# Tied entries of an attention tile added back in four column pieces, each with its own group of transposes

## Chip, cores and metric

One NeuronCore of a Trainium2 chip runs the whole program. The metric is the device time of one execution in microseconds (us), the median of three runs. Times inside the program come from one profiled execution. Engines: PE is TensorE, DVE is VectorE, ACT is ScalarE, POOL is GpSimd, SP issues most DMAs.

## What is computed

The reference chains four graph layers with a layer norm and a residual around each; x is 2048 x 512. The change lies in the second, the diffusion layer, which builds a sparse attention matrix twice (two steps) and multiplies with it:

```python
for s in range(STEPS):                       # STEPS = 2
    logits = (Xa @ W1) @ W2 @ (Xa @ W3).T    # 2048 x 2048
    # sort each row, softmax, keep the largest until their sum reaches P_TOP = 0.9,
    # softmax again over what was kept
    A = softmax(masked logits)
    Xf = R @ Xf
    Xa = A @ Xa
    Z = Z + (Xf @ U1s[s] + Xa @ U2s[s])
```

The kernel does not sort. It looks for the threshold of each row by halving an interval, and shares out the rest among the entries tied at the threshold.

## The kernel before

`diffuse` runs once per step, over 16 tiles of 128 rows. In a tile, `probs` (128 x 2048, float32, three buffers) holds the exponentials. Each engine has its own instruction queue, written out turn by turn by `turns`; semaphores join them. In turn t, PE and ACT work on the product of tile t-1, DVE searches tile t, and ACT with POOL begin the search of tile t+1. What matters around the change:

- **The search on ACT and POOL.** For tile t+1, 4 halvings in the first step and 5 in the second. A halving is two ACT operations over 2048 columns, Sign (line 1207) and Relu (line 1210), and eleven POOL operations on 128 x 1 columns (lines 977 to 989), called the narrow chain here. The first six need only the Sign's semaphore or each other; line 982 waits for the Relu too. The last (989) releases the next Sign. In ACT's queue, the Signs and Relus stand between the copies of the transposed weights: halving 0, `keep_at(0)`, `keep_at(1)`, two copies for the other product (1236, and 1240 in the first step), Sign of halving 1, `keep_at(2)`, Relu of halving 1, `keep_at(3)`, halving 2, and so on.
- **The search on DVE.** The last halvings of tile t: 4 in the first step, 7 in the second. Each is a pass over 2048 columns with two SBUF inputs (line 1030) and three narrow operations. DVE starts when line 997 has counted the end of ACT's and POOL's search of the tile. In the first step, two of its four passes stand behind `split_low` (line 1026), which makes the low half of `keep_at(0)` and `keep_at(1)`. Then come `split_low` 2, the row maximum of tile t+2 (line 1018), `split_low` 3, and the cut: two more passes (1055, 1066) and line 1101, which leaves in `probs` all but the tied entries and in `spare` what is to be added back.
- **The sum.** POOL adds `spare` to `probs` (line 972), after the three operations that begin the search of tile t+1 (965 to 967) and before that tile's narrow chains.
- **The product on PE.** `turn_a(g)` transposes four 128 x 128 blocks of the weights (columns 512 g to 512 g + 511) into a PSUM bank; ACT's `keep_at(g)` copies it to SBUF; `multiply(g)` uses it. PE's order is `turn_a` 0 and 1, one matmul, `turn_a` 2, `multiply` 0, `turn_a` 3, `multiply` 1, the transposes of line 1336, `multiply` 2 and 3, then the products with U1 (1343) and U2 (1355). Before `turn_a(0)`, PE waits for the whole sum.

```python
if exists(t, -1):                                       # POOL, line 970
    pool.wait_ge(cut_done, t)
    pool.tensor_tensor(probs[(lane - 1) % 3], probs[(lane - 1) % 3], spare, ALU.add).then_inc(added, 1)
```

Of the kernel before, what the change touches and what calls it, by code (L numbers as in the profile page):

```python
# [19 lines left out]
ALU = mybir.AluOpType  # L20
# [9 lines left out]
BANK = 512  # L30
# [14 lines left out]
class Chain:  # L45
# [13 lines left out]
    def wait(self):  # L59
        self.eng.wait_ge(self.sem, self.base + self.n)  # L60
# [76 lines left out]
def halving(k):  # L137

    return math.exp(-SEARCH / 2 ** (k + 1))
# [680 lines left out]
def diffuse(nc, m, s, u1, u2, q_in, q_out, xa_rows, xf_rows, y_in, y_out):  # L820
# [19 lines left out]
    probs = [m.f32(136 + 8 * k, N) for k in range(3)]  # L840
    spare = m.f32(160, N)
# [28 lines left out]
    def of(lane, k):  # L870

        return state[:, lane, k:k + 1]
# [5 lines left out]
    with ExitStack() as ctx:  # L878
        def sem(name):
            return ctx.enter_context(nc.semaphore(f"E{s}_" + name))  # L880
# [5 lines left out]
        dve_chain, max_chain, fallback, cut_done, added = (sem("dve_chain"), sem("max_chain"), sem("fallback"), sem("cut_done"),  # L886
                                                           sem("added"))
# [24 lines left out]
        def passes(tile, k):  # L912

            return (tile - 1) * scalar_steps + k
# [5 lines left out]
        def exists(t, ahead):  # L920

            return not isinstance(t, int) or 0 <= t + ahead < NT

        @block.sync
        def _(sp):
            sp.wait_ge(q_landed[1], 16)
            sp.dma_start(u1_sb, u1.rearrange("(k p) n -> p k n", p=P)).then_inc(u_in, 16)
            sp.dma_start(u2_sb, u2.rearrange("(k p) n -> p k n", p=P)).then_inc(u_in, 16)

            def turn(t, lane, loads):  # L930
                if isinstance(t, int) and t == -1:
                    if not first_step:
                        sp.dma_start(xa, rows(xa_rows)).then_inc(xa_in, 16)
                        sp.dma_start(xf, xf_rows.rearrange("(t p) a f -> p t a f", p=P)).then_inc(xf_in, 16)
                    return
                if exists(t, -1):
                    if first_step:
                        sp.wait_ge(low_done, t)
                        sp.dma_start(xf_rows[tile_rows(t - 1), :, :], halves).then_inc(xf_stored, 16)
                        sp.wait_ge(xa_kept, t)  # L940
                        sp.dma_start(xa_rows[tile_rows(t - 1), :], xt).then_inc(xa_stored, 16)
                    else:
                        wait(sp, y_done, t - 1)
                        sp.dma_start(y_old, y_in[tile_rows(t - 1), :]).then_inc(y_landed, 16)
                    if first_step:
                        sp.wait_ge(qk_kept, t * 2)
                        sp.dma_start(queries_of(q_out, t - 1), q_stage).then_inc(q_stored, 16)
                    sp.wait_ge(y_done, t)
                    sp.dma_start(y_out[tile_rows(t - 1), :], zt).then_inc(y_stored, 16)
            turns(sp, turn)  # L950
            sp.wait_ge(y_stored, 16 * NT)
            if first_step:
                sp.wait_ge(q_stored, 16 * NT)
                sp.wait_ge(xa_stored, 16 * NT)
                sp.wait_ge(xf_stored, 16 * NT)

        @block.gpsimd
        def _(pool):
            def turn(t, lane, loads):
                nxt = (lane + 1) % 3  # L960
                if exists(t, 1):
                    tile0 = isinstance(t, int) and t == -1
                    chain = Chain(pool, pool_chain, 0 if tile0 else t * pool_links + 5)
                    pool.wait_ge(exp_done, t + 2)
                    chain.count(pool.tensor_tensor(of(nxt, TARGET), of(nxt, TOTAL), p_top, ALU.mult))
                    chain.count(pool.tensor_scalar(of(nxt, NEG_HI), of(nxt, TOTAL), 0.0, -1.0, ALU.mult, ALU.add))
                    chain.link(pool.tensor_scalar(of(nxt, NEG_CUT), of(nxt, TOTAL), 0.0, -halving(0), ALU.mult, ALU.add))
                    if not tile0:
                        pool.sem_inc(searched, 1)
                if exists(t, -1):  # L970
                    pool.wait_ge(cut_done, t)
                    pool.tensor_tensor(probs[(lane - 1) % 3], probs[(lane - 1) % 3], spare, ALU.add).then_inc(added, 1)  # L972
                if exists(t, 1):
                    for k in range(0 if tile0 else scalar_steps):

                        pool.wait_ge(half_passed, passes(t + 1, k + 1))
                        chain.link(pool.tensor_tensor(of(nxt, COUNTED), of(nxt, SIGNS), nodes, ALU.add))  # L977
                        chain.link(pool.tensor_tensor(of(nxt, COUNTED), of(nxt, COUNTED), of(nxt, NEG_CUT), ALU.mult))
                        chain.link(pool.tensor_tensor(of(nxt, COUNTED), of(nxt, COUNTED), half, ALU.mult))
                        chain.link(pool.tensor_tensor(of(nxt, COUNTED), of(nxt, COUNTED), of(nxt, TARGET), ALU.add))  # L980
                        pool.wait_ge(passed, passes(t + 1, k + 1))
                        chain.link(pool.tensor_tensor(of(nxt, LACK), of(nxt, COUNTED), of(nxt, RELUS), ALU.subtract))
                        pool.sem_inc(lacking, 1)
                        chain.count(pool.tensor_scalar(of(nxt, KEEP), of(nxt, LACK), 0.0, None, ALU.is_le))
                        chain.link(pool.tensor_scalar(of(nxt, LOWER), of(nxt, LACK), 0.0, None, ALU.is_gt))
                        chain.count(pool.tensor_tensor(of(nxt, KEEP), of(nxt, KEEP), of(nxt, NEG_HI), ALU.mult))
                        chain.link(pool.tensor_tensor(of(nxt, LOWER), of(nxt, LOWER), of(nxt, NEG_CUT), ALU.mult))
                        chain.link(pool.tensor_tensor(of(nxt, NEG_HI), of(nxt, KEEP), of(nxt, LOWER), ALU.add))
                        chain.link(pool.tensor_tensor(of(nxt, NEG_CUT), of(nxt, NEG_HI), ratios[:, k + 1:k + 2], ALU.mult))
                        if k + 1 < scalar_steps:  # L990
                            pool.sem_inc(searched, 1)  # L991
                        if k == 1 and first_step and exists(t, -1):
                            pool.wait_ge(high_done, t)
                            pool.tensor_tensor(halves[:, 1, :], xt, halves[:, 0, :], ALU.subtract).then_inc(low_done, 1)
                    chain.count(pool.tensor_tensor(of(nxt, HI), of(nxt, NEG_HI), minus_one, ALU.mult))
                    chain.link(pool.tensor_tensor(of(nxt, CUT), of(nxt, NEG_CUT), minus_one, ALU.mult))
                    pool.sem_inc(searched, 1)  # L997
                    assert chain.n == (5 if tile0 else pool_links)
                elif first_step and exists(t, -1):
                    pool.wait_ge(high_done, t)  # L1000
                    pool.tensor_tensor(halves[:, 1, :], xt, halves[:, 0, :], ALU.subtract).then_inc(low_done, 1)
                if exists(t, -1):
                    pool.wait_ge(z_kept, t)
                    if first_step:
                        pool.tensor_tensor(zt, zt, xa[:, t - 1, :], ALU.add).then_inc(y_done, 1)
                    else:
                        pool.wait_ge(y_landed, t * 16)
                        pool.tensor_tensor(zt, zt, y_old, ALU.add).then_inc(y_done, 1)
            pool.wait_ge(ready, 2)
            turns(pool, turn)  # L1010

        @block.vector
        def _(dve):
# [22 lines left out]
            def refine(t, lane):  # L1036
# [12 lines left out]
                if exists(t, 2):  # L1049
                    row_max(t + 2, (lane + 2) % 3)  # L1050
                split_low(t, 3)
                wait(dve, added, t)
                chain.wait()

                chain.count(dve.scalar_tensor_tensor(spare, e, hi, e, ALU.is_le, ALU.mult, accum_out=below))
# [213 lines left out]
        def _(pe):  # L1269
# [8 lines left out]
            def turn(t, lane, loads):  # L1278
# [11 lines left out]
                weights = probs[(lane - 1) % 3]  # L1290

                def turn_a(g):
                    if g >= 2:
                        pe.wait_ge(at_ready, (t - 1) * 4 + (g - 1))
                    for j in range(4):
                        block_of = slice((4 * g + j) * P, (4 * g + j + 1) * P)
                        last = pe.transpose(ps_t[g % 2][:, j * P:(j + 1) * P], weights[:, block_of], m.eye[:, :])  # L1297
                    last.then_inc(a_turned, 1)
# [19 lines left out]
                pe.matmul(ps_x, m.eye16[:, :], xf[:, t - 1, 0, :], start=False, stop=False)  # L1318
                if exists(t, 2):
                    make_logits(t + 2, (lane + 2) % 3, loads)  # L1320
                pe.wait_ge(added, t)
                wait(pe, xt_kept, (t - 1) * 2)
                if first_step:
                    wait(pe, qk_kept, (t - 1) * 2)
# [451 lines left out]
```

## Time and profile before

| | |
|---|---|
| three runs, us | 2943.9, 2938.4, 2938.98 (median 2938.98) |
| span of the profiled execution, us | 2940.3 |
| busy share of that span | PE 76%, DVE 62%, ACT 44%, POOL 35% |
| mean granted TensorE clock | 0.877 |

The span runs from the first to the last instruction of the profiled execution and is 1.3 us above the median of the runs; nothing outside it is shown. Four views are used. The page's list of costly groups gives busy time and the idle time before each group with what ended it. The timeline gives each instruction with its start and duration; an instruction that is held at its start by something other than a semaphore shows as a long one. No engine is busy throughout, so the chain of waits around a tile has to be followed.

### The profile page before, as it was taken

To read this page: it belongs to the slowest core of one execution; us is meant where nothing else is said; L and a number is where in the kernel's file an instruction comes from. 1 tells how busy PE (TensorE), PEld (TensorE's weight loads), DVE (VectorE), ACT (ScalarE), POOL (GpSimd) and SP (SyncE) were. 2 spreads that over 40 slices of the span, in tenths; PEclk is the share of its full clock that TensorE was granted. 3 is DMA by queue.
4 is the path that set the end of the run, shared out by engine and by line. 5 is a ranking of instruction groups with operands and counts; after the bars stand their busy time and mean duration, and the time that the engine had idled before them with its cause. 6 is when DMAs were issued, how large, how long until landed. Compare 5 with 4: busy or idle time off the path is not lost. (4 is left out here: it accounts for less than half of the span.)

```text
span 2940.3 us, 32223 instructions
## 1 busy us (share of the span) xinstructions
PE 2221.7 (76%) x8779; PEld 983.1 (33%) x8779; DVE 1825.3 (62%) x3161; ACT 1300.1 (44%) x1485; POOL 1040.4 (35%) x1869
## 2 busy tenths in 40 slices
PE   4969999886588888887847777756776731999599
PEld 2522222234144444443313333323333310444244
DVE  3159999724687777776398677798767736512211
ACT  2447777513355556664145545534554323510300
POOL 0011111121356555565156665646556322000300
PEclk9979999898589999888868888877988975999799
DMA  5220010021100000000210000000000032420000
GB/s 207 101 69 0 29 29 1 0 96 36 35 21 23 17 24 20 23 20 20 102 70 8 16 8 8 16 8 8 8 9 15 15 125 110 176 75 0 4 25 29
DMA packets 50979, 117.98 MB, mean 40 GB/s; under 512 B 4808, under 2 KB 9800, under 8 KB 46728
## 3 DMA queue, kind: packets, MB, share of 16 engines
q1 hardware_dynamic: 47984, 114.92, 10.8%
q10 hardware_dynamic: 2848, 1.58, 0.2%
q14 instruction: 112, 0.92, 0.1%
q8 instruction: 35, 0.57, 0.1%
HBM read 86.00 MB, written 30.47 MB: 40 GB/s over the span
## 5 line engine op out<-in xcount | busy, mean ns | idle before, releaser
L1030 DVE SCALAR_TENSOR_TENSOR scratch<-arena 128x2048 int8<-128x2048 f32 x185 | 493.5, 2667 | 177.8 <-POOLq L997 177.7
L1207 ACT ACTIVATE scratch<-arena 128x2048 int8<-128x2048 f32 x135 | 269.9, 1999 | 420.0 <-POOLq L991 233.9
L528 DVE SCALAR_TENSOR_TENSOR arena<-arena,scratch 128x1024 f32<-128x1024 f32 x256 | 312.7, 1284 | 38.1 <-ACT arena L505 38.1
L505 ACT ACTIVATE arena<-arena,scratch 128x1024 f32<-128x1024 f32 x256 | 273.1, 1138 | 94.2 <-PE banks L577 84.2
L1297 PE MATMUL banks<-eye,arena 128*128 128x128 f32 x512 | 113.9, 381 | 241.8 <-POOL arena L972 238.0
L1210 ACT ACTIVATE scratch<-arena 128x2048 int8<-128x2048 f32 x135 | 269.7, 1998 | 2.6
L571 PE MATMUL banks<-arena,scratch 128*64 128x512 f32 x1024 | 240.3, 608 | 33.1 <-DVE arena L528 26.4
L1309 PE MATMUL banks<-arena 128*128 128x512 f32 x512 | 235.6, 608 | 0.6 <-ACT arena L1236 0.4
L1317 PE MATMUL banks<-arena 128*128 128x512 f16 x1024 | 229.0, 382 | 0.0
L1274 PE MATMUL banks<-arena 64*128 64x512 f32 x256 | 146.1, 720 | 78.4 <-ACT arena L1215 51.2
L972 POOL TENSOR_TENSOR arena<-arena 128x2048 f32<-128x2048 f32 x32 | 180.0, 5626 | 46.2 <-DVE arena L1101 41.7
L1297 PEld LDWEIGHTS banks<-eye,arena 128*128 128x128 f32 x512 | 89.1, 198 | 294.5 <-POOL arena L972 205.1
L1306 PE MATMUL banks<-arena 128*128 128x512 f16 x768 | 182.6, 393 | 0.0
L977 POOL TENSOR_TENSOR arena<-arena,norm 128x1 f32<-128x1 f32 x135 | 84.3, 624 | 268.9 <-ACT scratch L1207 268.9
L493 POOL COPY scratch<-arena 128x256 f32 (+1 forms) x64 | 60.2, 942 | 324.2 <-PE banks L577 324.2
L1343 PE MATMUL banks<-arena 128*128 128x512 f32 x256 | 131.8, 663 | 47.7 <-ACT arena L1247 47.7
L710 POOL TENSOR_TENSOR norm<-norm,minus_half 128x16 f32<-128x16 f32 x4 | 11.6, 2910 | 380.6 <-DVEq L716 380.6
L1317 PEld LDWEIGHTS banks<-arena 128*128 (+1 forms) x1024 | 100.8, 99 | 135.4 <-issue 23.9
L1647 PE MATMUL banks<-arena 128*128 128x512 f16 x512 | 115.3, 385 | 30.5 <-PEq L1449 30.5
L1355 PE MATMUL banks<-arena 128*128 128x512 f32 x256 | 130.1, 656 | 11.0 <-ACT arena L1255 11.0
L571 PEld LDWEIGHTS banks<-arena,scratch 128*64 128x64 f32 x1024 | 68.7, 138 | 201.5 <-issue 140.8
L1309 PEld LDWEIGHTS banks<-arena 128*128 128x128 f32 x512 | 96.9, 198 | 109.1 <-issue 102.3
(257 smaller groups left out, 3782.6 us busy)
## 6 DMA issues: line engine op xcount, KB each, us to landing
arena<-in_adj_t SPq DMA_DIRECT2D x16, 1024.0 KB, 4.8
arena<-in_adj SPq DMA_DIRECT2D x16, 1024.0 KB, 7.4
arena<-u_rows SPq DMA_DIRECT2D x4, 2048.0 KB, 9.8
x_rows<-arena SPq DMA_DIRECT2D x8, 1024.0 KB, 4.3
y_rows<-arena SPq DMA_DIRECT2D x32, 256.0 KB, 2.0
arena<-x_rows SPq DMA_DIRECT2D x2, 4096.0 KB, 18.2
arena<-in_x SPq DMA_DIRECT2D x4, 1024.0 KB, 13.7
arena<-in_x SPq DMA_DIRECT2D x1, 4096.0 KB, 16.1
```

The source lines that it names most:

```text
L505: act.activation(weights[:, slot * 4 + q, :], u_all[r % 2][:, q, :], ACT.Exp, bias=bias).then_inc(exp_done, 1)
L528: dve.scalar_tensor_tensor(w, w, d_at(m.dst_floor, t, quad * 4 + q), m.adj_t[:, t, half * HALF:(half + 1) * HALF], ALU.max, ALU.mult).then ...
L571: pe.matmul(ps_sum[pair][64 * q:64 * q + 64, c * BANK:(c + 1) * BANK], own[:, slot, (2 * pair + q) * HD:(2 * pair + q + 1) * HD], weights[ ...
L972: pool.tensor_tensor(probs[(lane - 1) % 3], probs[(lane - 1) % 3], spare, ALU.add).then_inc(added, 1)
L1030: chain.link(dve.scalar_tensor_tensor(junk_dve, e, old, e, ALU.is_gt, ALU.mult, accum_out=below))
L1207: act.activation(junk_act, probs[nxt], ACT.Sign, bias=of(nxt, NEG_CUT), accum_out=of(nxt, SIGNS)).then_inc(half_passed, 1)
L1210: act.activation(junk_act, probs[nxt], ACT.Relu, bias=of(nxt, NEG_CUT), accum_out=of(nxt, RELUS)).then_inc(passed, 1)
L1274: last = pe.matmul(ps_logits[:, c * BANK:(c + 1) * BANK], q_ring[lo:hi_part, lane, :], keys[:, c * BANK:(c + 1) * BANK], start=True, stop= ...
L1297: last = pe.transpose(ps_t[g % 2][:, j * P:(j + 1) * P], weights[:, block_of], m.eye[:, :])
L1306: last = pe.matmul(ps_x, at_halves[:, g % 3, a, j * P:(j + 1) * P], xf[:, 4 * g + j, b, :], start=first and a == b, stop=final and a == 1)
L1309: last = pe.matmul(ps_x, at[:, g % 3, j * P:(j + 1) * P], xa[:, 4 * g + j, :], start=first, stop=final)
L1317: pe.matmul(ps_x, m.adj_t[:, j, tile_rows(t - 1)], xf[:, j, k, :], start=j == 0 and k == 0, stop=False)
```

## The change

POOL's sum of a tile is issued as four instructions of 512 columns, each of which counts `added` up by one. PE's single wait before `turn_a(0)` goes; each `turn_a(g)` waits for piece g instead. DVE's wait before line 1055, which protects `spare`, counts four per tile.

```diff
                 if exists(t, -1):
                     pool.wait_ge(cut_done, t)
-                    pool.tensor_tensor(probs[(lane - 1) % 3], probs[(lane - 1) % 3], spare, ALU.add).then_inc(added, 1)
+                    for g in range(4):
+                        quarter_of = slice(g * BANK, (g + 1) * BANK)
+                        pool.tensor_tensor(probs[(lane - 1) % 3][:, quarter_of], probs[(lane - 1) % 3][:, quarter_of],
+                                           spare[:, quarter_of], ALU.add).then_inc(added, 1)
...
-                wait(dve, added, t)
+                wait(dve, added, t * 4)
...
                 def turn_a(g):
+                    pe.wait_ge(added, (t - 1) * 4 + (g + 1))
                     if g >= 2:
                         pe.wait_ge(at_ready, (t - 1) * 4 + (g - 1))
...
-                pe.wait_ge(added, t)
                 wait(pe, xt_kept, (t - 1) * 2)
```

POOL's queue at the sum, before (E0_ marks the first step's semaphores; `pool_chain` is POOL's wait for its own narrow operations):

```order
L967 TENSOR_SCALAR arena<-arena 128x1
L972 TENSOR_TENSOR arena<-arena 128x2048 [waits E0_pool_chain,E0_cut_done]
L977 TENSOR_TENSOR arena<-arena,norm 128x1 [waits E0_half_passed]
L978 TENSOR_TENSOR arena<-arena 128x1 [waits E0_pool_chain]
L979 TENSOR_TENSOR arena<-arena,norm 128x1 [waits E0_pool_chain]
```

And the same place of the changed kernel, where lines from 977 on are three higher:

```order
L967 TENSOR_SCALAR arena<-arena 128x1
L974 TENSOR_TENSOR arena<-arena 128x512 [waits E0_pool_chain,E0_cut_done]
L974 TENSOR_TENSOR arena<-arena 128x512 x3
L980 TENSOR_TENSOR arena<-arena,norm 128x1 [waits E0_half_passed]
L981 TENSOR_TENSOR arena<-arena 128x1 [waits E0_pool_chain]
```

The sum has become four instructions, the last three without a wait, and the narrow chain still follows directly.

PE's queue at the transposes in a tile of the first step, before (L130 and L1321 set up the wait for the whole sum):

```order
L130 REGISTER_ALU [waits E0_added]
L1297 MATMUL banks<-eye,arena 128x128 [waits E0_qk_kept,E0_xt_kept]
L1297 MATMUL banks<-eye,arena 128x128 x7
L1328 ISA
L1328 MATMUL banks<-arena,eye 128x512
L1294 ISA
L1297 MATMUL banks<-eye,arena 128x128 [waits E0_at_low]
L1297 MATMUL banks<-eye,arena 128x128 x3
```

And of the changed kernel:

```order
L1301 MATMUL banks<-eye,arena 128x128 [waits E0_added]
L1301 MATMUL banks<-eye,arena 128x128 x3
L1296 REGISTER_ALU
L1301 MATMUL banks<-eye,arena 128x128 [waits E0_added]
L1301 MATMUL banks<-eye,arena 128x128 x3
L1331 ISA
L1331 MATMUL banks<-arena,eye 128x512
L1296 REGISTER_ALU
L1301 MATMUL banks<-eye,arena 128x128 [waits E0_at_low,E0_added]
L1301 MATMUL banks<-eye,arena 128x128 x3
```

The eight transposes of the first two groups have become two runs of four with a wait each, and the third group waits for its piece as well as for the copies.

## Rows read from the trace of the kernel before

**Rows 1.** The page, costliest groups: busy, mean ns | idle before, releaser.

```profile
L1297 PE MATMUL banks<-eye,arena 128*128 128x128 f32 x512 | 113.9, 381 | 241.8 <-POOL arena L972 238.0
```

**Rows 2.** Timeline, POOL, a tile of the first step: start, duration, engine, line.

```profile
1014.75 4.50 POOL L972 TENSOR_TENSOR arena<-arena 128x2048 f32<-128x2048 f32 x1 [0.18 <-POOL arena L967]
...
1020.29 0.19 POOL L982 TENSOR_TENSOR arena<-arena 128x1 f32<-128x1 f32 x1
...
1021.84 0.19 POOL L989 TENSOR_TENSOR arena<-arena,norm 128x1 f32<-128x1 f32 x1
...
1029.92 0.19 POOL L989 TENSOR_TENSOR arena<-arena,norm 128x1 f32<-128x1 f32 x1
...
1047.19 0.19 POOL L982 TENSOR_TENSOR arena<-arena 128x1 f32<-128x1 f32 x1 [4.23 <-ACT scratch L1210]
```

**Rows 3.** Timeline, ACT, the same tile.

```profile
1016.78 2.00 ACT L1210 ACTIVATE scratch<-arena 128x2048 int8<-128x2048 f32 x1
...
1020.46 0.60 ACT L1228 ACTIVATE arena<-banks 128x512 f16<-128x512 f32 x1 [1.59 <-PE banks L1297]
...
1023.17 1.99 ACT L1207 ACTIVATE scratch<-arena 128x2048 int8<-128x2048 f32 x1
...
1025.15 0.58 ACT L1228 ACTIVATE arena<-banks 128x512 f16<-128x512 f32 x1
1025.63 1.99 ACT L1210 ACTIVATE scratch<-arena 128x2048 int8<-128x2048 f32 x1
...
1044.96 1.99 ACT L1210 ACTIVATE scratch<-arena 128x2048 int8<-128x2048 f32 x1
```

**Rows 4.** Timeline, DVE, the same tile.

```profile
1021.09 0.69 DVE L1026 SCALAR_TENSOR_TENSOR arena<-banks,arena 128x512 f16<-128x512 f32 x1 [6.30 <-ACT arena L1228]
...
1022.55 2.34 DVE L1030 SCALAR_TENSOR_TENSOR scratch<-arena 128x2048 int8<-128x2048 f32 x1
...
1029.30 2.28 DVE L1018 TENSOR_REDUCE arena<-banks 128x1 f32<-128x2048 f32 x1
...
1031.72 0.69 DVE L1026 SCALAR_TENSOR_TENSOR arena<-banks,arena 128x512 f16<-128x512 f32 x1
1032.33 2.37 DVE L1055 SCALAR_TENSOR_TENSOR arena<-arena 128x2048 f32<-128x2048 f32 x1
```

**Rows 5.** Timeline, all engines, a tile of the second step behind the sum.

```profile
1636.88 5.78 DVE L1030 SCALAR_TENSOR_TENSOR scratch<-arena 128x2048 int8<-128x2048 f32 x1
...
1643.39 2.34 DVE L1030 SCALAR_TENSOR_TENSOR scratch<-arena 128x2048 int8<-128x2048 f32 x1
...
1643.59 2.19 POOL L982 TENSOR_TENSOR arena<-arena 128x1 f32<-128x1 f32 x1
...
1646.46 0.19 POOL L986 TENSOR_TENSOR arena<-arena 128x1 f32<-128x1 f32 x1
1646.46 2.34 DVE L1030 SCALAR_TENSOR_TENSOR scratch<-arena 128x2048 int8<-128x2048 f32 x1
1646.60 2.25 POOL L987 TENSOR_TENSOR arena<-arena 128x1 f32<-128x1 f32 x1
...
1649.47 2.00 ACT L1207 ACTIVATE scratch<-arena 128x2048 int8<-128x2048 f32 x1 [5.71 <-POOLq L991]
```

**Rows 6.** Timeline, all engines, the first step's last tiles.

```profile
1384.00 2.53 DVE L1030 SCALAR_TENSOR_TENSOR scratch<-arena 128x2048 int8<-128x2048 f32 x1
...
1416.87 1.27 POOL L1005 TENSOR_TENSOR arena<-arena 128x512 f32<-128x512 f32 x1 [19.32 <-ACT arena L1264]
```

**Rows 7.** Timeline, POOL, later in the second step's tile.

```profile
1655.19 2.31 POOL L987 TENSOR_TENSOR arena<-arena 128x1 f32<-128x1 f32 x1
...
1662.50 1.07 POOL L982 TENSOR_TENSOR arena<-arena 128x1 f32<-128x1 f32 x1 [1.19 <-ACT scratch L1210]
```

**Rows 8.** Timeline, PE, two tiles of the second step.

```profile
1671.42 5.40 PE L1355 MATMUL banks<-arena 128*128 128x512 f32 x8 [0.69 <-ACT arena L1255]
...
1834.96 3.70 PE L1355 MATMUL banks<-arena 128*128 128x512 f32 x8 [0.69 <-ACT arena L1255]
```

## Prediction

> **What bounds the kernel now.** I read first the page's list of costly groups, to see who waits for the sum; then the timeline, one engine after the other, through one tile of each step, to see which waits close into a loop from tile to tile. PE's transposes stand idle 238.0 us for POOL's sum [rows 1], 7.4 us in each of 32 tiles. That is much of what PE waits for, but PE does not set the tile's end alone. In the first step (period 41.15 us in most tiles) the loop is this: POOL's three starting operations, the sum and beside it ACT's Sign and Relu of halving 0, PE's transposes, ACT's copies, Sign 1, POOL's narrow chain, Sign 2, and from there a chain of ACT and PE work to the last Relu [the 1044.96 row in rows 3], POOL's last chain, DVE's first pass. In the second step (some 54.5 us) the Signs run through POOL as well.
>
> The reader is to see one more thing: DVE's passes and POOL's operations exclude each other. A pass of 2.34 us took 5.78 while POOL's sum ran; a narrow operation of 0.19 took 2.19 when issued 0.20 behind a pass's start, and 2.25 at 0.14 behind the next one [rows 5]. Between two passes POOL gets in three or four narrow operations. So a narrow chain of 2.6 us that meets passes needs 6.08 from the first pass's start to the Sign it releases (1643.39 to 1649.47) [rows 5]. In the first step the chain of halving 0 escapes this: its last operation starts at 1021.84, before the pass at 1022.55 [rows 2, 4]. That pass starts late because DVE waits for ACT's copies, which wait for the transposes, which wait for the sum.
>
> **The change, part by part, first step.** *Four pieces.* A sum over 512 columns with nothing against it takes 1.27 [rows 6]. Four are 5.08 at most, against 4.50 for the whole [rows 2], so +0.58 on POOL's queue; nothing below 4.50 is to be had. DVE has no pass then, it waits for the copies, so no pass gets between the pieces here. The narrow chain, queued behind them, moves from 1021.84 to 1022.42 for its last operation, and line 982 from 1020.29 to 1020.87 [rows 2].
>
> *Earlier transposes.* The first piece is done at 1014.75 + 1.27 = 1016.02 instead of 1019.25. ACT is busy with the Relu until 1016.78 + 2.00 = 1018.78 [rows 3], so the first copy starts there and not at 1020.46: 1.68 of the 3.23 arrive. PE's added waits cost nothing: `turn_a(3)`, the last, stands behind `multiply(0)`, long after piece 4 at 1019.83. DVE's wait ahead of line 1055 comes later still.
>
> *What the earlier copies release.* `split_low` follows its copy by 0.63 (1020.46 to 1021.09), a second one and the pass follow 0.61 apart, as 1031.72 to 1032.33 [rows 3, 4]. So the pass starts at 1018.78 + 0.63 + 1.22 = 1020.63, ahead of line 982 at 1020.87. The chain is caught by two passes, as it is in the second step with a distance of 0.20. I take that row's 6.08: Sign 1 starts at 1026.71 instead of 1023.17 [rows 3]. **+3.54** per tile. ACT itself would have been ready near 1021.1.
>
> *From Sign 1 to POOL's next release.* Before, 1023.17 to 1029.92 = 6.75, with one hold by DVE's second pass in it [rows 2, 3]. After, both passes are over. Relu follows by 2.46, line 982 by 2.23 more (1044.96 to 1047.19), line 989 by 1.55 (1020.29 to 1021.84): 6.24. That is −0.51, if nothing holds it. DVE's next pass, line 1055, comes at copy +1.98, split +0.63, row maximum +0.61, next split +2.42, pass +0.61: 6.25. The two meet. A narrow operation that starts with a pass goes first (0.19 at 1646.46, the pass's own start) [rows 5]; in the rows I looked at, those up to 0.02 behind a pass's start went through, those 0.05 behind were held. I take it to go through: −0.51. Held, it ends with the pass, as 2.31 instead of 0.19 [rows 7], so +2.12 − 0.51 = +1.61.
>
> *Sum.* 13 tiles of the first step have a sum of 4.50 us (the one in rows 2 is the fifth). 13 x (3.54 − 0.51) = **+39** us; held, 13 x 5.15 = +67. At the step's two ends the first tile costs 2 or 3 more and the last tiles, which search nothing, give as much back; I take 0.
>
> **Second step.** Here the sum waits for a pass, and the next pass waits for the sum (5.78) [rows 5]. From that row the sum ran until 1636.88 + 3.44 = 1640.3, give or take 0.2, and so from 1636.0. In pieces, each gap between passes takes one: a 512-column sum held the waiting pass by only 0.19 (2.53 instead of 2.34) and the next operation in POOL's queue did not get ahead of that pass [rows 6]. Passes then start at 1637.07 and every 3.07 + 0.19 = 3.26 behind: 1640.3, 1643.6, 1646.9. Piece 4 is done near 1647.1. The narrow chain, queued behind it, is held by the last pass until 1649.2, needs 2.6, and Sign 1 starts near 1652.0 instead of 1649.47: +2.55. DVE gains 2.3, which nothing waits for. But the chain now runs behind DVE's passes, so the later holds of 2.31 and 1.07 [rows 7] fall away: −2.12 − 0.88 = −3.00. Net −0.45, in 12 tiles **−5** us. In three others (two whose sum follows line 1101 directly, and the last) the delay is shed only in part; between 0 and the second step's full delay of some 6 us each I take 3.5: **+10**.
>
> TensorE's clock: line 1355, which is on the loop, ran at the lower of its two levels (1.2 of 2.4 GHz) in 8 tiles (5.40 and near) and at the upper in the others (3.70) [rows 8]; before the slow ones PE had stood idle some 3.6 us. Its idle stretches change length, so this term is between 8 x −1.7 = −14 and, with four more slow, +7. I take 0.
>
> Total: 39 − 5 + 10 = +44. From the profiled execution's 2940.3, which lies 1.3 above the median: 2940.3 + 44 − 1.3 = **2983**. Its own range, with the clock and the three odd tiles: 2962 to 3000.
>
> **Rivals.** *The tie goes the other way.* Line 1055's pass takes hold before the narrow operation, in all 13 tiles: +67 + 5 = 3011. PE then waits longer for ACT before line 1343 (some 4.4 us, an estimate from the same walk); if the clock falls there, 1.7 more a tile, 3033. For it: the tie is within 0.02. Against it: 1646.46.
>
> *POOL keeps the pair.* If four instructions without a wait, and the chain behind, are served without letting a waiting pass in, Sign 1 of the first step waits only for 1022.42 and starts near 1022.7, −0.5; in the second step the pieces end at 1641.1, the chain 2.6 later, Sign 1 near 1644.0, −5.5 a tile. With half of that kept to the tile's end: 2939 − 6 − 33 = 2900, faster. It decides at the first pass that waits behind a piece. The Trainium skill, GPSIMD Engine Reference, Instruction dispatch, says that each of POOL's cores starts the next instruction as soon as it has finished its share of the one before; by that rule the pair might never come free between pieces. Rows 5 and 6 speak against it: passes got in between back-to-back POOL work each time.
>
> *Hidden.* If the chain of halving 0 has slack that the walk overlooks, nothing moves: 2939 to 2944.
>
> **How the numbers follow.** Forecast 0.52, tie lost 0.27, POOL keeps the pair 0.06, hidden 0.05; the other 0.10 for a loss of another size (a mixture of tiles, or a lower clock). The range 2955 to 3028 takes in the first two with their bounds and most of the last. A measurement of this kernel tells 0.2%, 6 us, from no change. Slower 0.88, within it 0.05, faster 0.07.
>
> **What would show it.** In a tile of the first step: four sums of about 1.27, the first transposes some 3.2 us earlier relative to the sum's start, DVE's pass about 6 us behind the sum's start instead of 7.8, one narrow operation of each of two gaps (982 and 987 by the old numbers) lasting 2.1 to 2.3, Sign 1 some 12 us behind the sum's start instead of 8.4, and a period of 44.2 (46.3 if the tie is lost). In the second step: a piece between every two passes, none of 5.78, the period within 1 us of before. The prediction is wrong if the narrow chain of halving 0 runs through in 2.6 us.

## The result, and the profile after

| | before | after |
|---|---|---|
| median of four runs, us | 2940.89 | 2999.64 |
| span of the profiled execution, us | 2940.3 | 2991.9 |

The ratio is 1.0204, with an interval of 1.0183 to 1.0225: the change costs 58.8 us where 44 were forecast. From 977 on, lines of the changed kernel are three higher (four at PE's transposes): 982 is now 985, 987 is 990, 989 is 992, DVE's pass 1030 is 1033, the cut's first pass 1055 is 1058, Sign 1207 is 1210, the transposes 1297 are 1301, the products 1343 and 1355 are 1346 and 1358.

The page of the changed kernel, its span and two of its costly groups (busy, mean ns | idle before, releaser):

```profile
span 2991.9 us, 32375 instructions
...
L1210 ACT ACTIVATE scratch<-arena 128x2048 int8<-128x2048 f32 x135 | 270.1, 2001 | 505.0 <-POOLq L994 318.8
...
L1301 PE MATMUL banks<-eye,arena 128*128 128x128 f32 x512 | 117.2, 372 | 223.7 <-POOL arena L974 204.0
```

And the Signs on the page of the kernel before:

```profile
L1207 ACT ACTIVATE scratch<-arena 128x2048 int8<-128x2048 f32 x135 | 269.9, 1999 | 420.0 <-POOLq L991 233.9
```

The transposes wait 204.0 us for the sum instead of 238.0 [rows 1], so the change does what it says. Nothing is gained by it, as the time goes elsewhere: ACT's Signs wait 318.8 us for POOL's queue instead of 233.9.

The timeline of an ordinary tile of the first step, changed kernel, all engines (start, duration, engine, line):

```profile
900.51 2.00 ACT L1210 ACTIVATE scratch<-arena 128x2048 int8<-128x2048 f32 x1 [6.73 <-POOLq L969]
900.61 4.94 POOL L974 TENSOR_TENSOR arena<-arena 128x512 f32<-128x512 f32 x4 [0.18 <-POOL arena L967]
901.93 0.66 PE L1301 MATMUL banks<-eye,arena 128*128 128x128 f32 x4 [1.96 <-POOL arena L974]
...
904.64 1.06 ACT L1231 ACTIVATE arena<-banks 128x512 f16<-128x512 f32 x2
905.24 1.29 DVE L1029 SCALAR_TENSOR_TENSOR arena<-banks,arena 128x512 f16<-128x512 f32 x2 [4.60 <-ACT arena L1231]
...
906.45 2.34 DVE L1033 SCALAR_TENSOR_TENSOR scratch<-arena 128x2048 int8<-128x2048 f32 x1
906.58 2.26 POOL L985 TENSOR_TENSOR arena<-arena 128x1 f32<-128x1 f32 x1
...
909.52 2.34 DVE L1033 SCALAR_TENSOR_TENSOR scratch<-arena 128x2048 int8<-128x2048 f32 x1
909.66 2.25 POOL L990 TENSOR_TENSOR arena<-arena 128x1 f32<-128x1 f32 x1
...
912.53 2.00 ACT L1210 ACTIVATE scratch<-arena 128x2048 int8<-128x2048 f32 x1 [5.59 <-POOLq L994]
...
918.78 2.34 DVE L1058 SCALAR_TENSOR_TENSOR arena<-arena 128x2048 f32<-128x2048 f32 x1
918.78 0.19 POOL L992 TENSOR_TENSOR arena<-arena,norm 128x1 f32<-128x1 f32 x1
919.06 2.00 ACT L1210 ACTIVATE scratch<-arena 128x2048 int8<-128x2048 f32 x1 [1.48 <-POOLq L994]
```

Read it against [rows 2 to 4]. Before, DVE's pass stood 7.80 behind the sum's start and the narrow chain of halving 0 had ended ahead of it. Now the pass stands 5.84 behind (906.45 - 900.61) and the chain starts two of its eleven operations 0.13 and 0.14 behind passes: 2.26 and 2.25 instead of 0.19. Sign 1 starts 11.92 behind the sum's start instead of 8.42. At 918.78 the tie of the prediction is seen: line 992 and the cut's pass start in the same instant, and the narrow operation goes through.

The timeline of a tile of the second step, changed kernel:

```profile
1685.50 2.34 DVE L1033 SCALAR_TENSOR_TENSOR scratch<-arena 128x2048 int8<-128x2048 f32 x1
1685.54 13.24 POOL L974 TENSOR_TENSOR arena<-arena 128x512 f32<-128x512 f32 x4 [0.18 <-POOL arena L967]
...
1688.58 2.54 DVE L1033 SCALAR_TENSOR_TENSOR scratch<-arena 128x2048 int8<-128x2048 f32 x1
1689.02 1.12 PE L1301 MATMUL banks<-eye,arena 128*128 128x128 f32 x4 [4.49 <-POOL arena L974]
...
1691.85 2.54 DVE L1033 SCALAR_TENSOR_TENSOR scratch<-arena 128x2048 int8<-128x2048 f32 x1
...
1698.39 2.54 DVE L1033 SCALAR_TENSOR_TENSOR scratch<-arena 128x2048 int8<-128x2048 f32 x1
1698.74 2.23 POOL L980 TENSOR_TENSOR arena<-arena,norm 128x1 f32<-128x1 f32 x1
...
1703.68 2.00 ACT L1210 ACTIVATE scratch<-arena 128x2048 int8<-128x2048 f32 x1 [9.03 <-POOLq L994]
...
1710.20 2.00 ACT L1210 ACTIVATE scratch<-arena 128x2048 int8<-128x2048 f32 x1 [1.48 <-POOLq L994]
```

A piece slips in ahead of each pass, which waits 0.20 for it (2.54 instead of 2.34). No pass is held for 5.78 any more, and the four pieces take 13.24 us.

**Where the 51.6 us of the two profiles lie**, by the start of DVE's first pass in each tile:

| stretch | before | after | difference |
|---|---|---|---|
| first step, first tile with a sum | 39.3 | 46.2 | +6.9 |
| next twelve tiles, together | 494.2 | 532.1 | +37.9 |
| last of the first step | 43.2 | 47.6 | +4.4 |
| between the steps | 93.3 | 90.5 | -2.8 |
| second step | 832.5 | 839.2 | +6.7 |
| rest of the program | | | -1.5 |

Of the twelve, ten take 44.0 to 44.1 and two take 45.7 and 45.8. PE's timeline shows why; here are the U1 products of two neighbouring tiles, changed kernel:

```profile
923.82 3.70 PE L1346 MATMUL banks<-arena 128*128 128x512 f32 x8 [2.09 <-ACT arena L1250]
967.84 5.40 PE L1346 MATMUL banks<-arena 128*128 128x512 f32 x8 [2.10 <-ACT arena L1250]
```

The same eight matmuls take 3.70 at the upper level of the clock (granted 1.00 over 923 to 928) and 5.40 when part of them runs at the lower one (granted 0.76 over 967 to 974). The idle time ahead of them is the same to 0.01 us. In the kernel before the first step shows them at 3.60 to 3.70.

### The profile page after: what moved, and what is told of

It reads as the page before. It is cut to its first block and busy times, and to the rows that moved or that the text cites. A ratio compares the mean times of both kernels' runs of the same rounds, so it can differ in the third digit from the quotient of the medians.

```text
span 2991.9 us, 32375 instructions
## 1 busy us (share of the span) xinstructions
PE 2258.3 (75%) x8779; PEld 984.5 (33%) x8779; DVE 1791.7 (60%) x3161; ACT 1295.8 (43%) x1485; POOL 1092.3 (37%) x1965
## 3 DMA queue, kind: packets, MB, share of 16 engines
q1 hardware_dynamic: 47984, 114.92, 10.7%
## 5 line engine op out<-in xcount | busy, mean ns | idle before, releaser
L1033 DVE SCALAR_TENSOR_TENSOR scratch<-arena 128x2048 int8<-128x2048 f32 x185 | 450.6, 2435 | 250.4 <-POOLq L1000 250.2
L1210 ACT ACTIVATE scratch<-arena 128x2048 int8<-128x2048 f32 x135 | 270.1, 2001 | 505.0 <-POOLq L994 318.8
L974 POOL TENSOR_TENSOR arena<-arena 128x512 f32<-128x512 f32 x128 | 288.2, 2281 | 44.0 <-DVE arena L1104 39.4
L1301 PE MATMUL banks<-eye,arena 128*128 128x128 f32 x512 | 117.2, 372 | 223.7 <-POOL arena L974 204.0
L1313 PE MATMUL banks<-arena 128*128 128x512 f32 x512 | 254.8, 650 | 0.3 <-ACT arena L1239 0.3
L1321 PE MATMUL banks<-arena 128*128 128x512 f16 x1024 | 229.4, 383 | 0.0
L1310 PE MATMUL banks<-arena 128*128 128x512 f16 x768 | 199.2, 419 | 0.0
L1301 PEld LDWEIGHTS banks<-eye,arena 128*128 128x128 f32 x512 | 79.5, 187 | 291.6 <-POOL arena L974 252.9
L980 POOL TENSOR_TENSOR arena<-arena,norm 128x1 f32<-128x1 f32 x135 | 70.3, 521 | 261.7 <-ACT scratch L1210 261.7
L1346 PE MATMUL banks<-arena 128*128 128x512 f32 x256 | 125.5, 636 | 39.2 <-ACT arena L1250 39.2
L1321 PEld LDWEIGHTS banks<-arena 128*128 (+1 forms) x1024 | 100.9, 99 | 135.9 <-issue 24.4
L1313 PEld LDWEIGHTS banks<-arena 128*128 128x128 f32 x512 | 105.6, 215 | 116.7 <-issue 116.1
L1358 PE MATMUL banks<-arena 128*128 128x512 f32 x256 | 133.1, 669 | 11.0 <-ACT arena L1258 11.0
L985 POOL TENSOR_TENSOR arena<-arena 128x1 f32<-128x1 f32 x135 | 67.1, 497 | 197.9 <-ACT scratch L1213 194.9
L1650 PE MATMUL banks<-arena 128*128 128x512 f16 x512 | 114.4, 383 | 30.5 <-PEq L1452 30.5
```

Of the source, the lines that this page charges most:

```text
L974: pool.tensor_tensor(probs[(lane - 1) % 3][:, quarter_of], probs[(lane - 1) % 3][:, quarter_of], spare[:, quarter_of], ALU.add).then_inc(a ...
L1033: chain.link(dve.scalar_tensor_tensor(junk_dve, e, old, e, ALU.is_gt, ALU.mult, accum_out=below))
L1210: act.activation(junk_act, probs[nxt], ACT.Sign, bias=of(nxt, NEG_CUT), accum_out=of(nxt, SIGNS)).then_inc(half_passed, 1)
L1310: last = pe.matmul(ps_x, at_halves[:, g % 3, a, j * P:(j + 1) * P], xf[:, 4 * g + j, b, :], start=first and a == b, stop=final and a == 1)
L1313: last = pe.matmul(ps_x, at[:, g % 3, j * P:(j + 1) * P], xa[:, 4 * g + j, :], start=first, stop=final)
L1321: pe.matmul(ps_x, m.adj_t[:, j, tile_rows(t - 1)], xf[:, j, k, :], start=j == 0 and k == 0, stop=False)
```

## The experiments

The theory is a **collision**: earlier transposes bring DVE's pass forward onto POOL's narrow chain. Its rivals are a **price of the pieces** themselves (more instructions, four waits on PE), a fall of TensorE's **clock** (rivals 1 and 2 of the expectations), and a loss in the **second step**. Each comparison has runs of the kernel before on the same chip.

**Change in the first step alone.** The second step keeps the whole sum.

```diff
-                    for g in range(4):
-                        quarter_of = slice(g * BANK, (g + 1) * BANK)
+                    for g in range(4 if first_step else 1):
+                        quarter_of = slice(g * BANK, (g + 1) * BANK) if first_step else slice(0, N)
...
-                    pe.wait_ge(added, (t - 1) * 4 + (g + 1))
+                    if first_step:
+                        pe.wait_ge(added, (t - 1) * 4 + (g + 1))
+                    elif g == 0:
+                        pe.wait_ge(added, t)
```

> The change in the first step only; the second step keeps its whole sum and its one wait. Collision theory (the earlier copies let DVE's pass start inside POOL's narrow chain of halving 0): nearly the whole loss is here, first step's period 44.0 us or 45.8, against 41.1 before, total +48 to +56 us. Rival 1 (the four operations and the added waits themselves cost): the loss would be shared by tiles, half of it here, +25 to +30. Rival 2 (the loss is TensorE's clock): +10 to +20, and Sign 1 as early as before.

Measured: 2991.46 against 2941.38, ratio 1.0173 [1.0142, 1.0205], +50.1. From its first pass to the first pass of its last tile, the first step takes 669.0, as in the whole change (668.0). The loss sits there. Sign 1 stands 11.93 behind the sum's start in its ordinary tiles, so the clock alone, which would leave Sign 1 where it was, is out.

**Change in the second step alone.** The same edit with the condition turned round (`not first_step`).

> The change in the second step only. Collision theory: 0.5 to 0.9 us less in each of the ordinary tiles, 3.5 to 6 more in the three odd ones, total 0 to +10 us, the first step as before (41.1). Rival 1: +25 to +30. Rival 2: up to +20 or down to -10, by how many tiles run line 1355 (here three or four lines higher) slowly.

Measured: 2952.10, ratio 1.0043 [1.0027, 1.0059], +10.7, just over the upper edge of what was expected. The first step, counted the same way, is back at 615.8 (618.6 before). The two halves sum to 60.8, against 58.8 for the change.

**Four pieces, but PE waits for all of them.**

```diff
-                    pe.wait_ge(added, (t - 1) * 4 + (g + 1))
+                    if g == 0:
+                        pe.wait_ge(added, t * 4)
```

> Four pieces as in the change, but PE waits for all four before its first transpose, as before. Collision theory: the copies come no earlier, DVE's pass stays behind the narrow chain, Sign 1 starts about 0.5 us later than before in the first step, so 13 x 0.5 = +7 us there, and within 8 us of before in the second step: total 0 to +15. Rival 1, pieces as such: nearly the whole loss stays, +40 to +60. Rival 2: between.

Measured: 2944.94, ratio 1.0019 [1.0005, 1.0032], +3.6. The timeline of an ordinary first-step tile of this kernel:

```profile
892.08 4.93 POOL L974 TENSOR_TENSOR arena<-arena 128x512 f32<-128x512 f32 x4 [0.18 <-POOL arena L967]
...
897.07 1.97 PE L1302 MATMUL banks<-eye,arena 128*128 128x128 f32 x8 [5.69 <-POOL arena L974]
...
900.31 2.34 DVE L1033 SCALAR_TENSOR_TENSOR scratch<-arena 128x2048 int8<-128x2048 f32 x1
```

The pieces are there (4.93 together, against 4.50 whole), DVE's pass stands 8.23 behind the sum's start, and the period is 41.5 instead of 41.15. So the pieces cost the 0.4 that they are longer. The other 2.5 us a tile of the change come from the transposes starting earlier. As the cause of the loss in the first step, a price of the pieces is out.

In the second step the pieces have a price of their own. The three odd tiles take 54.0, 53.9 and 54.4 in this kernel, against 46.8, 48.5 and 51.4 before, although PE waits for the whole sum: what they cost does not come from earlier transposes. The ordinary tiles make up for it (52.2 to 52.6, with the U2 products at 3.70 in all of them), and the step is 3.5 shorter than before (829.0 against 832.5).

**The change, with DVE held back until the narrow chain of halving 0 is through.** The early transposes stay, the collision goes.

```diff
                         split_low(t, 1)
+                        if first_step and exists(t, 1):
+                            dve.wait_ge(searched, searches(t + 1, 2))
```

> The change, and in the first step DVE waits, after it has made the low halves 0 and 1, until POOL's narrow chain of halving 0 of the next tile is over, before it starts its third pass. Collision theory: the copies stay early, the chain runs through in 2.6 us, Sign 1 starts some 12.0 - 3.9 = 8.1 us behind Sign 0 instead of 12.0, period 40.7 to 41.2: total -8 to +8 us against before. Rival 1 and rival 2: the wait holds DVE longer still, so the time is as with the change or worse, +50 or more.

Measured: 2949.83, ratio 1.0037 [1.0025, 1.0049], +8.5, half a microsecond over the edge. The timeline of a first-step tile of this kernel (Sign is line 1212 here):

```profile
892.57 2.00 ACT L1212 ACTIVATE scratch<-arena 128x2048 int8<-128x2048 f32 x1 [6.72 <-POOLq L969]
892.67 4.94 POOL L974 TENSOR_TENSOR arena<-arena 128x512 f32<-128x512 f32 x4 [0.18 <-POOL arena L967]
...
897.31 1.29 DVE L1029 SCALAR_TENSOR_TENSOR arena<-banks,arena 128x512 f16<-128x512 f32 x2 [4.60 <-ACT arena L1233]
...
898.64 0.19 POOL L985 TENSOR_TENSOR arena<-arena 128x1 f32<-128x1 f32 x1
...
900.19 0.19 POOL L992 TENSOR_TENSOR arena<-arena,norm 128x1 f32<-128x1 f32 x1
900.46 2.00 ACT L1212 ACTIVATE scratch<-arena 128x2048 int8<-128x2048 f32 x1 [1.45 <-POOLq L994]
900.46 2.35 DVE L1033 SCALAR_TENSOR_TENSOR scratch<-arena 128x2048 int8<-128x2048 f32 x1 [1.86 <-POOLq L994]
```

Line 985 takes 0.19 again, Sign 1 stands 7.79 behind the sum's start, and the period is 41.1. One wait on DVE takes the whole loss out of the ordinary tiles. What is left, +8.5, is of the size of the second step's +10.7, and lies there in the profiled execution: the first step takes 617.0 (618.6 before), the second 844.8 (832.5). The collision is shown as the cause of the loss in the first step. That DVE idles 1.86 for it costs nothing: in this step Sign 1 is late, not DVE. Yet the earlier transposes bring nothing even now, as the period is that of before; PE goes into the U1 products without idle time in both kernels, so an earlier Sign has nothing to bring forward there.

**The kernel before, with the same wait.** The edit is the same two lines, in the kernel without pieces.

> The kernel before with the same wait on DVE alone (first step). The whole sum delays the copies, so DVE's pass already stands behind the chain: collision theory says the wait is met when it is reached, -3 to +3 us. If the wait itself bought time in the run before (a rival to the collision theory), this kernel would be 20 us or more faster than before.

Measured: 2935.90 against 2936.92, ratio 0.9995 [0.9977, 1.0013]. The wait alone is worth nothing, so what it took back in the run above is the change's own loss, and not a gain of another kind.

**The change with a wait in the second step too.** There DVE waits for the chain of halving 0 ahead of its fourth pass, besides the wait above.

```diff
                     old, new = (CUT, CUT2) if (k - before) % 2 == 0 else (CUT2, CUT)
+                    if not first_step and not tile0 and k == before + 3 and exists(t, 1):
+                        dve.wait_ge(searched, searches(t + 1, 2))
```

> The change with that wait, and in the second step DVE also waits for the same chain before its fourth pass, from the second tile on. Collision theory: there the pieces run back to back behind the third pass, the chain goes through in 2.6 us, and Sign 1 starts some 10.5 us behind Sign 0 instead of 18.2; part is lost again to later passes, so about 2 us less in a tile, -20 to -40 us against before. If DVE were a bound of the second step, it would be slower than before by 3 us a tile, +40.

Measured: 2915.05, ratio 0.9927 [0.9905, 0.9949], -21.9: faster than both kernels.

**The kernel before with both waits.** This asks whether the pieces have a part in that gain.

> The kernel before with both waits: shows whether the pieces are worth anything once DVE keeps out of the chain. The whole sum costs 0.4 us less on POOL and the transposes come some 3 us later, where ACT has the Relu to do anyway: within 6 us of the run with the change and both waits, -15 to -40 us against before.

Measured: 2913.18, ratio 0.9920 [0.9890, 0.9950], -23.7. The pieces have no measurable part in it. The timeline of a second-step tile of this kernel:

```profile
1631.61 2.34 DVE L1030 SCALAR_TENSOR_TENSOR scratch<-arena 128x2048 int8<-128x2048 f32 x1
1631.66 6.65 POOL L972 TENSOR_TENSOR arena<-arena 128x2048 f32<-128x2048 f32 x1 [0.18 <-POOL arena L967]
...
1639.35 0.20 POOL L982 TENSOR_TENSOR arena<-arena 128x1 f32<-128x1 f32 x1
...
1640.90 0.19 POOL L989 TENSOR_TENSOR arena<-arena,norm 128x1 f32<-128x1 f32 x1
1641.18 2.35 DVE L1030 SCALAR_TENSOR_TENSOR scratch<-arena 128x2048 int8<-128x2048 f32 x1 [6.41 <-POOLq L991]
1641.47 1.99 ACT L1211 ACTIVATE scratch<-arena 128x2048 int8<-128x2048 f32 x1
```

Line 982 takes 0.20 where it was held for 2.19 [rows 5]. Sign 1 stands 9.81 behind the sum's issue (1641.47 - 1631.66), where it was 15.62 before. The tile period falls from 54.5 to 51.2, though DVE idles 6.41 for it.

**One narrow operation more ahead of the tie.** The changed kernel with one narrow operation of halving 1's chain repeated in the first step (and POOL's count of them raised by one), so that its last comes some 0.27 later, just behind the start of the cut's pass.

```diff
                         chain.link(pool.tensor_tensor(of(nxt, NEG_HI), of(nxt, KEEP), of(nxt, LOWER), ALU.add))
+                        if first_step and k == 1:
+                            chain.link(pool.tensor_tensor(of(nxt, NEG_HI), of(nxt, KEEP), of(nxt, LOWER), ALU.add))
```

> The change with one narrow operation more (a repeated one, 0.27 us) in POOL's chain of halving 1, first step only. If the tie between that chain's last operation and DVE's pass of line 1055 (here 1058) is what the forecast and its first rival hang on, the tie is now lost in every tile: period 46.2 to 46.5 instead of 44.0, and in more tiles line 1343 (here 1346) runs at the lower clock, +1.7 each: 3020 to 3050 us. If there is no such tie, 0.27 us in each of 13 tiles, +4 us.

Measured: 3038.73 against 2936.92 for the kernel before, ratio 1.0340 [1.0309, 1.0372]: +101.8, which is 43 more than the change cost. The timeline of a first-step tile of this kernel (the pass is line 1060 here, the repeat 993, the last operation 994):

```profile
925.32 2.35 DVE L1060 SCALAR_TENSOR_TENSOR arena<-arena 128x2048 f32<-128x2048 f32 x1
925.33 0.20 POOL L993 TENSOR_TENSOR arena<-arena 128x1 f32<-128x1 f32 x1
925.60 2.11 POOL L994 TENSOR_TENSOR arena<-arena,norm 128x1 f32<-128x1 f32 x1
...
927.80 2.00 ACT L1212 ACTIVATE scratch<-arena 128x2048 int8<-128x2048 f32 x1 [3.68 <-POOLq L996]
...
932.55 5.40 PE L1348 MATMUL banks<-arena 128*128 128x512 f32 x8 [4.29 <-ACT arena L1252]
```

The repeat, 0.01 behind the pass, goes through, and the operation 0.28 behind is held for 2.11. PE idles 4.29 here (2.61 at the least), and the U1 products run at 5.25 to 5.40 in every ordinary tile of the step. The period is 47.8 to 47.9: 44.0, and 2.1 for the hold, and 1.7 for the clock.

## The prediction, point by point

**The collision in the first step: right, in mechanism and size.** "Sign 1 starts at 1026.71 instead of 1023.17", +3.54, measured +3.50 (11.92 against 8.42). From Sign 1 to POOL's next release, -0.51, measured -0.50 (6.25 from 912.53 to 918.78, against 6.75). The period of 44.2 is 44.0 in ten tiles. The Trainium skill, SBUF — State Buffer, SBUF: two separate sides, says that a DVE operation with two SBUF inputs and a POOL operation that reads SBUF lock the shared port pair for a whole instruction, and whichever starts first blocks the other. The 2.26 at 906.58 agrees. At 918.78 the two start in the same instant, and the rows show neither of them held (0.19, and 2.34 for the pass).

**The tie: as chosen in the twelve ordinary tiles, lost at both ends.** That it fell as chosen is partly luck: the sum left 0.01 between the two (6.24 and 6.25), and the same walk was off by 0.11 at the first hold (line 982 was put 0.24 behind its pass and came 0.13 behind). The rival was priced at 46.3 a tile, or 48.0 with the lower clock, 3033 in all. The last experiment made it so in nearly every tile: 47.9, and 3038.7.

**"At the step's two ends the first tile costs 2 or 3 more ...; I take 0": the step that failed.** The timeline of the changed kernel in the first tile that has a sum, and in the last one of the step:

```profile
826.03 2.34 DVE L1058 SCALAR_TENSOR_TENSOR arena<-arena 128x2048 f32<-128x2048 f32 x1
826.09 2.33 POOL L992 TENSOR_TENSOR arena<-arena,norm 128x1 f32<-128x1 f32 x1
...
833.26 6.21 PE L1346 MATMUL banks<-arena 128*128 128x512 f32 x8 [4.24 <-ACT arena L1250]
...
1406.30 2.36 DVE L1058 SCALAR_TENSOR_TENSOR arena<-arena 128x2048 f32<-128x2048 f32 x1
...
1406.60 2.11 POOL L991 TENSOR_TENSOR arena<-arena 128x1 f32<-128x1 f32 x1
...
1413.82 5.40 PE L1346 MATMUL banks<-arena 128*128 128x512 f32 x8 [4.01 <-ACT arena L1250]
```

In the first tile the narrow operation comes 0.06 behind the pass and the tie is lost: 2.33. The products behind it fall to the lower clock, 6.21. That tile costs +6.9, and the gap between the steps gives 2.8 back: +4.1 where 0 was taken. In the last tile no row maximum stands ahead of the cut's pass, so the pass comes earlier, a narrow operation is held for 2.11, and the clock falls too: +4.4 instead of the +3.0 that the sum had for it. The kernel before had a narrow operation held in this tile as well:

```profile
1359.27 2.34 DVE L1055 SCALAR_TENSOR_TENSOR arena<-arena 128x2048 f32<-128x2048 f32 x1
1359.30 2.36 POOL L989 TENSOR_TENSOR arena<-arena,norm 128x1 f32<-128x1 f32 x1
```

It took 43.2 there, against 41.1 in the run with the change in the second step alone, whose first step is the same; so +4.4 understates what the change costs in this tile. The walk through one middle tile did not hold for the tiles at the ends, where a pass or a tile of work is missing.

**The clock, "I take 0": short by 3.4 in the ordinary tiles.** Line 1346 took 5.40 in two of the twelve, and 6.21 and 5.40 in the two end tiles. For this term the forecast had looked at line 1355 of the second step alone; line 1343 stood only in the rival of the lost tie.

**Second step: right in the ordinary tiles, short in the odd ones.** Sign 1 stands 18.14 behind the sum's issue instead of 15.62 (1649.47 - 1633.85 before): +2.52 where +2.55 was forecast. The stretch to Sign 2 is 6.52 instead of 8.66, -2.14 where -2.12 was. Periods are 53.9 and 52.5 instead of 54.5 and 52.8. The three odd tiles "I take 3.5" each cost +6.0, +2.5 and +6.0 (46.8 to 52.8, 48.5 to 51.0, 51.4 to 57.4): 14.5 for the forecast's 10. The rest of the step gives 7.8 back, 2.6 of it in one tile that falls back to a longer search (92.3 to 89.7).

**POOL keeps the pair: out.** Passes of 2.54 stand between the pieces, so the pair comes free between two instructions, and a waiting pass takes it. The Trainium skill, GPSIMD Engine Reference, Instruction dispatch, says that a core starts its next instruction as soon as it has finished its share of the one before; in these rows that does not keep a waiting pass out. **Hidden: out**, by the first-step experiments.

**The rest.** The two profiled executions differ by 51.6 us, 7.6 over the forecast: the terms above, and small ones. The medians differ by 58.8, since the profiled execution is the fastest of the four of the changed kernel (2993.89, its span and 2.0, and 5.75 below its median) and that of before, if 2.0 is added to its span too, lies 1.4 above its own. So 2999.64 is 17 above the forecast and only just inside the forecast's own range of 2962 to 3000. Two of the three slower executions show a lower mean clock (0.868 and 0.869 against 0.872), the third the same. Where their time lies is not in a trace; more tiles with products at 5.40 would do it, but this is argued and not shown.

## What to carry to other kernels

A wait that ends earlier moves everything behind it, also an operation whose lateness kept it out of the way of another engine: before taking a wait away, list what starts earlier, and which engine's operations it would then hold or be held by. Where a long operation collides with a chain of short ones on the loop, hold back the long one by a wait on the chain's end: it cost nothing here in the first step and gave 24 us where both steps had it, nearly all of it in the second. Walk the first and the last tile too, since a collision decided by 0.05 us comes out another way where one operation is missing.

## What had not been expected of the hardware

The loss of a tie is sharp, and the clock doubles it. A narrow POOL operation 0.00 or 0.01 us behind a DVE pass's start takes 0.19 or 0.20; 0.06 behind, 2.33. Over the ten traces, none that started up to 0.02 behind a pass was held (72 of them), and all from 0.05 to 0.30 behind were (575); in between both occur. That hold of 2.1 us lengthened PE's idle stretch ahead of the U1 products (2.61 to 4.30 in the last experiment) and part of them ran at the lower level, another 1.7. And in the changed kernel two tiles with idle stretches of 2.09 and 2.10 ahead of the same products ran at different levels (3.70 and 5.40), so that idle stretch alone does not tell which level comes.
